# Token stage in halves, five patch groups and two gate sums placed among other stages

### What does this kernel compute?

```python
# x: (32, 3, 96, 96) images, x_txt: (32, 77) ids; every h[b] has 36 + 77 = 113 rows of 192, float32
xn = (x - mu) * rsqrt(var + 1e-5) * ln_w + ln_b          # mu, var over a whole image
tokens = patches(conv1x1(xn)) @ proj_w.T + proj_b + pos   # 36 rows
h = concat(tokens, one_hot(x_txt, 8000) @ table)          # ids outside the table give zeros
h = h + linear_attention(layernorm(h))                    # 12 heads, relu(q), relu(k)
n = layernorm(h)
scores = softmax(mean(n, rows) @ Wg.T)                    # one of 3 experts for each image
h = h + w[sel] * ffn[sel](n)
h = h + learner(layernorm(h))                             # inner weights updated once in each image
h = h + moe(rmsnorm(h))                                   # 4 of 16 experts for each row
```

### Which lines change?

The moments of the image patches are taken by halves of the images. Six patch groups come ahead of the attention, and the other five stand one each behind the first five pairs of it. The row statistics of h for the attention are taken by quarters of the images: the first quarter ahead of the attention, the others inside the first seven pairs. The text ids outside the table point to an added row of zeros, and the masking passes are gone. The gate's means come straight from h as products with the column of reciprocal deviations, sixteen images at a time: the first half behind pair 10 of the attention, the second behind pair 0 of the experts. The learner's weights are prepared behind expert pair 4; the statistics for the learner are taken by halves, one inside the expert stage and one inside the learner's first step. Loops over pairs in the attention and expert stages are written out.

```diff
+PATCHES = (B + GRP - 1) // GRP      # 11
+AHEAD = 6
+QUART = B // 4
+HALF = B // 2
...
 TensorE
+            patch_mean(0)
+            patch_spread(0)
+            pe.wait_ge(S["tok_bias0"], 2)
+            patches(0)
+            patch_bias()
+            patch_mean(1)
+            patch_spread(1)
+            for g in range(1, AHEAD):
+                patches(g)
...
             def att_turn(t, slot):
+                if t == 12:
+                    pe.wait_ge(S["gate0_gm"], 1)
+                if t == 13:
+                    pe.wait_ge(S["gate0_step"], 1)
...
+            def gate0_mean(half):
+                c = slice(half * HALF, (half + 1) * HALF)
+                pe.wait_ge(S["ln_ready"], 5 + half)
+                pe.matmul(bank[0][0:HC, 0:2 * HALF].rearrange("p (k b) -> p k b", k=2), ones[0:N, 0:HC],
+                          shift[:, c].rearrange("p (a b) -> p a b", a=1).broadcast_to([N, 2, HALF]), start=True, stop=False)
+                for j in range(HALF):
+                    b = half * HALF + j
+                    for k in range(2):
+                        ins = pe.matmul(bank[0][0:HC, HALF * k + j:HALF * k + j + 1], h[:, b, k * HC:k * HC + HC],
+                                        rstd[:, b:b + 1], start=False, stop=(j == HALF - 1 and k == 1))
+                ins.then_inc(S["gate0_mean"], 1)
...
+            att_turn(0, 0)
+            for t in range(PAIRS):
+                slot = t % 2
                 att_weights(t, slot)
+                if t > 0:
                     att_fraction(t - 1, 1 - slot)
+                if t + 1 < PAIRS:
                     att_turn(t + 1, 1 - slot)
+                if t >= 2:
                     att_project(t - 2, slot)
                 att_product(t, slot)
+                if t > 0:
                     att_turn_back(t - 1, 1 - slot)
+                if AHEAD + t < PATCHES:
+                    pe.wait_ge(S["att_ksm"], t + 1)
+                    patches(AHEAD + t)
+                if t == 10:
+                    pe.wait_ge(S["att_xTs"], t + 2)
+                    gate0_mean(0)
+                if t == 11:
+                    pe.wait_ge(S["att_xTs"], t + 2)
+                    gate0_logit(0)
             att_fraction(PAIRS - 1, 1)
             att_project(PAIRS - 2, 0)
             att_turn_back(PAIRS - 1, 1)
-            over_pairs(pe, gate0)
...
+            pe.wait_ge(S["att_xTs"], PAIRS)
             ffn_turn(0, 0)
+            att_project(PAIRS - 1, 1)
+            pe.wait_ge(S["load_ffn"], 80)
+            pe.wait_ge(S["gate0_ready"], 1)
+            pe.wait_ge(S["att_h"], PAIRS)
+            for t in range(PAIRS):
+                if t == B // 4:
+                    pe.wait_ge(S["gate0_ready"], 2)
+                ffn(t, t % 2)
+                if t == 0:
+                    pe.wait_ge(S["ffn_xTs"], t + 2)
+                    gate0_mean(1)
+                if t == 1:
+                    pe.wait_ge(S["ffn_xTs"], t + 2)
+                    gate0_logit(1)
+                if t == 4:
+                    pe.wait_ge(S["ffn_xTs"], t + 2)
+                    inner_weights()
...
             ttt_turn(0)
             ttt_query(0)
             ttt_token(0)
+            pe.wait_ge(S["ffn_h"], B)
             ttt_target(0)
...
 VectorE
+            def first_stats(q):
+                for slot in range(2):
+                    dve.wait_ge(S[f"tok_piece{slot}"], 16 * pieces_of(slot, last_group(q)))
+                dve.wait_ge(S[f"gathered{q}"], 16 * QUART)
+                for b in range(QUART * q, QUART * (q + 1)):
+                    ins = V.bn_stats(stats[:, b, :], h[:, b, :])
+                link(ins)
+                finish_stats(QUART * q, QUART * (q + 1))
+
+            patch_stats(0)
+            patch_root(0)
+            patch_stats(1)
+            patch_scale(0)
+            patch_bias()
+            patch_root(1)
+            patch_add(0)
+            patch_scale(1)
+            patch_add(1)
+            patch_scale(2)
+            patch_add(2)
+            patch_scale(3)
+            patch_add(3)
+            first_stats(0)
+            patch_scale(4)
+            patch_add(4)
+            patch_scale(5)
+            patch_add(5)
...
+            for t in range(PAIRS):
+                slot = t % 2
+                att_keys(t, slot)
+                if t > 0:
+                    att_divide(t - 1, 1 - slot)
+                att_query(t, slot)
+                if AHEAD + t < PATCHES:
+                    patch_scale(AHEAD + t)
+                att_sums(t, slot)
+                if t >= 2:
                     att_rest(t - 2, slot)
+                if AHEAD + t < PATCHES:
+                    patch_add(AHEAD + t)
+                if t == 0:
+                    first_stats(1)
+                if t == 3:
+                    first_stats(2)
+                if t == 6:
+                    first_stats(3)
+                if t == 9:
+                    dve.wait_ge(S["att_stat"], HALF // 2)
+                    finish_stats(0, HALF)
+                if t == 10:
+                    gate0_product(0)
+                if t == 11:
+                    gate0_less(0)
+                if t == 13:
+                    gate0_choose(0)
+            normalise(0, 0, S["ffn_xn"], S["att_xT"], PAIRS - 1)
+            normalise(1, 1, S["ffn_xn"], S["att_xT"], PAIRS)
...
+                if t == HALF // 2 + 1:
+                    dve.wait_ge(S["ffn_stat"], HALF)
+                    finish_stats(0, HALF)
             ffn_hT(B - 1, 1)
             ffn_add(B - 1, 1)
+            dve.wait_ge(S["tw_done"], 1)
+            dve.wait_ge(S["ffn_stat"], B)
...
                 if inside:
                     ttt_step(t, weighted)
+                if t == 0:
+                    finish_stats(HALF, B)
```

More of the change, by code:

```diff
@@ L57 @@
[L57 to L61, removed]
@@ L69, in when, with pieces, pieces_of, last_group @@
         eng.wait_ge(sem, n)
[L72 to L82, removed]
+def pieces(g):
+    return min(GRP, B - g * GRP)
+def pieces_of(slot, g):
+    return sum(pieces(x) for x in range(slot, g + 1, 2))
+def last_group(q):
+    return (QUART * q + QUART - 1) // GRP
 def over_fours(eng, step, count):
@@ L144, in build @@
         slots_d = nc.dram_tensor("slots", [SLOTS, RW], F32, kind="Internal").ap()
+        patch_bank = [bank[2 + g % 2] if g < AHEAD else bank[2] for g in range(PATCHES)]
         ycomb_d = nc.dram_tensor("ycomb", [DUMP + PADS * 128, C], F32, kind="Internal").ap()
@@ L194, in build @@
         idxc = sb("idxc", [NW, B], I32)
-        idxm = sb("idxm", [N, B], I32)
+        idxn = sb("idxn", [NW, B], I32)
         dump = sb("dump", [128, PADS])
-        keep = sb("keep", [N, 2, B])
         lnwb = early([128, 2, XW])
@@ L350, in _, with put @@
                 sp.dma_start(dst, src).then_inc(S["load_ttt"], 16)
-            def put(g, slot, count):
+            def put(g):
                 sp.wait_ge(S["tok_sum"], g + 1)
[L355 to L364, removed]
+                for j in range(pieces(g)):
+                    sp.dma_start(h[0:NI, g * GRP + j, :], tok[NI * j:NI * j + NI, g % 2, :])\
+                      .then_inc(S[f"tok_piece{g % 2}"], 16)
+            for g in range(PATCHES):
+                put(g)
+            sp.wait_ge(S["tok_xg"], PATCHES)
             load_rows(w1, f1_d, S["load_ffn"])
@@ L573, in att_xT, with att_values @@
                     .then_inc(S["att_xTs"], 1)
-            def attention(t, slot):
+            def att_values(t):
                 act.wait_ge(S["att_ks"], t + 1)
                 when(act, S["att_prod"], t - 1)
-                nc.scalar.copy(vS[:, slot, :, :, 0:HC].rearrange("p i h c -> p i h c"),
+                nc.scalar.copy(vS[:, t % 2, :, :, 0:HC].rearrange("p i h c -> p i h c"),
                                wide[0][0:N, :, C:2 * C].rearrange("p i (h c) -> p i h c", h=2))\
                     .then_inc(S["att_vs"], 1)
[L582 to L587, removed]
@@ L600, in _, with gate0_exp @@
[L600 to L611, removed]
+            def gate0_exp(half):
+                act.wait_ge(S["gate0_step"], half + 1)
+                c = slice(half * HALF, (half + 1) * HALF)
+                nc.scalar.activation(gsm[:, 1, c].rearrange("p b e -> p (b e)"), gsm[:, 0, c].rearrange("p b e -> p (b e)"),
+                                     ACT.Exp).then_inc(S["gate0_exp"], 1)
@@ new lines, in _ @@
+            att_normalise(0)
+            att_normalise(1)
+            att_xT(0)
+            for t in range(PAIRS):
+                att_values(t)
+                if t + 1 < PAIRS:
+                    att_xT(t + 1)
+                if t > 0:
+                    att_oT(t - 1)
+                if t + 2 < PAIRS:
+                    att_normalise(t + 2)
+                if AHEAD + t < PATCHES:
+                    patch_normalise(AHEAD + t)
+                if t == 12:
+                    gate0_exp(0)
@@ L837, in _ @@
             pe.wait_ge(S["const_ready"], 1)
[L838 to L847, removed]
```

(210 more changed lines are left out.)

268 lines of the change are left out of this document (91 added, 177 removed).

### What did one profiled run look like?

How to read it: one execution, slowest core, us unless ns; L and a number is a source line. 1 busy time by engine, 2 the same in 40 slices (tenths; PEclk the granted TensorE clock), 3 DMA queues, 4 the chain that set the end, 5 groups by cost and what they waited for, 6 DMA issues and landing times.

```text
span 1174.4 us, 20716 instructions
## 1 busy us (share of the span) xinstructions
PE 959.8 (82%) x4948; PEld 715.4 (61%) x4949; DVE 609.5 (52%) x2133; ACT 414.9 (35%) x1018; POOL 408.0 (35%) x458
## 2 busy tenths in 40 slices
PE   0819999789999995899898986379999999999800
PEld 0717888767767774677777765246666666666500
DVE  5453454422222224678868886425555555555446
ACT  2523332332222222465555543223333333333300
POOL 5700000000000002135656665726666666665500
PEclk9969999769999997989979986569999999999955
DMA  8240000000000003801111111322222222222297
GB/s 251 61 133 1 0 1 0 1 1 1 1 0 0 0 1 106 192 21 47 49 48 54 46 49 52 120 55 75 77 77 75 76 76 77 77 76 69 64 259 214
DMA packets 50656, 75.88 MB, mean 65 GB/s; under 512 B 10272, under 2 KB 41292, under 8 KB 50191
## 3 DMA queue, kind: packets, MB, share of 16 engines
q1 hardware_dynamic: 31730, 44.53, 14.6%
q0 software_dynamic: 13824, 27.21, 7.1%
q10 hardware_dynamic: 5056, 3.57, 1.1%
HBM read 43.13 MB, written 31.25 MB: 63 GB/s over the span
## 4 chain that ended last, share of the span: by engine, by line
PE 67%; DVE 13%; DMA 6%; issue 6%; ACT 3%; SPq 3%; POOL 2%; ACTq 0%; DVEq 0%; POOLq 0%
PE bank L1230 8%; PE wide L1004 7%; PE bank L1249 7%; PE wide L1230 7%; PE bank L1022 5%; PE wide L892 4%; DMA out<-inner 3%; PE wide L1140 3%; PE bank L1239 3%; PE bank L1221 2%; SPq L356 2%; PE bank L898 2%; PE bank L941 2%; PE bank L1013 2%; PE bank L1102 1%
## 5 line engine op out<-in xcount | busy, mean ns | idle before, releaser
L491 POOL DMA_INDIRECT ycomb<-inner,dest x128 | 128.8, 1006 | 61.8 <-issue 54.9
L471 POOL DMA_INDIRECT slots<-rows,slot_s x128 | 125.6, 981 | 67.3 <-issue 34.2
L435 POOL MEMSET rows<- 32x4656 f32 x1 | 4.0, 3972 | 392.9 <-DVE stats L1550 392.9
L796 ACT COPY inner<-bank 96x256 f32<-96x256 f32 x128 | 47.1, 368 | 181.7 <-PE bank L1221 181.7
L1249 PE MATMUL bank<-early,inner 97*128 (+1 forms) x512 | 109.0, 335 | 0.7 <-DVE inner L1855 0.7
L500 POOL TENSOR_TENSOR inner<-inner 128x192 f32<-128x192 f32 x128 | 74.3, 581 | 85.9 <-ACT inner L803 53.2
L1230 PE MATMUL bank<-early,inner 97*128 (+1 forms) x256 | 99.2, 510 | 5.7 <-issue 4.7
L1841 DVE COPY inner<-inner 128x1 f32<-128x1 f32 x128 | 19.7, 154 | 155.7 <-PE bank L1230 73.8
L1004 PE MATMUL wide<-rows,xT 97*113 (+1 forms) x256 | 96.5, 500 | 1.7 <-issue 1.7
L1230 PE MATMUL wide<-early,inner 97*128 (+1 forms) x256 | 96.5, 499 | 0.6 <-ACT inner L796 0.6
L1249 PEld LDWEIGHTS bank<-early,inner 97*128 97x128 f32 (+1 forms) x512 | 81.4, 192 | 6.5 <-issue 6.4
(11 more groups left out here) (283 smaller groups left out, 1984.0 us busy)
## 6 DMA issues: line engine op xcount, KB each, us to landing
inner<-slots SPq DMA_DIRECT2D x128, 97.0 KB
inner<-ycomb SPq DMA_DIRECT2D x16, 672.0 KB
early<-in_m SPq DMA_DIRECT2D x1, 4608.0 KB
rows<-in_x SPq DMA_DIRECT2D x4, 864.0 KB, 8.2
rows<-in_f SPq DMA_DIRECT2D x2, 1728.0 KB
out<-inner ACTq DMA_DIRECT2D x16, 168.0 KB
early<-in_m SPq DMA_DIRECT2D x1, 2304.0 KB
slots<-rows,slot_s POOLq DMA_INDIRECT x128, 2.4
```

Of the source, the lines that this page charges most:

```text
L471: G.indirect_dma_start(out=slots_d, out_offset=bass.IndirectOffsetOnAxis(ap=slot_s[:, t, k:k + 1], axis=0), in_=rowbuf[:, slot, k, :], in_ ...
L491: G.indirect_dma_start(out=ycomb_d, out_offset=bass.IndirectOffsetOnAxis(ap=dest[:, slot, :], axis=0), in_=ys[:, slot % 2, :], in_offset=N ...
L796: nc.scalar.copy(xTm[0:HC, slot % 2].rearrange("p h n -> p (h n)"), bank[0][0:HC, 0:256])\
```

### How long did it take before?

| | us |
|---|---|
| median of 3 runs (1179.9 to 1181.19) | 1180.0 |
| profiled execution, its own time | 1176.52 |
| its span | 1174.4 |
| PE busy | 959.8 (82%) |
| PEld busy | 715.4 (61%) |
| DVE busy | 609.5 (52%) |
| ACT busy | 414.9 (35%) |
| POOL busy | 408.0 (35%) |

### What did the forecast say?

TensorE was taken to bound the kernel inside the stages and to wait between them. Terms: -22 + 14.5 + 4 - 6.5 - 8 = -18 us, giving 1162 us, range 1150 to 1172.

### Faster or slower?

The kernel now needs 0.76% more time.

The changed kernel took 1187.83 us as a median of 11 runs (1183.33 to 1195.17), the kernel before 1179.92 us (1175.26 to 1183.94). The ratio is 1.0076, with a 95% interval of 1.0055 to 1.0096: slower, where 1162 us was forecast. The profiled execution took 1188.19 us.

The account below looks back on a forecast made before the run.

Parts of the forecast that it names:

- the price of the five late groups: In the attention: five late groups put 2.20 us each plus a bank wait of about 0.7 onto full TensorE, 14.5 us back.
- The slower side that was named: Ahead of the attention: in-order DVE holds its start near 88 while moved work costs 18.5 us: 1184 us; chance of slower 0.04.
- the gap ahead of it: Ahead of the attention: it begins near 66 us and not 88.3, 22 us saved.
- Row statistics inside the attention: In the attention: three blocks on DVE, about 5.4 us each, mostly fit its idle time; 4 us back.
- The gate: Between attention and experts: one-column products keep some 21 us, 31 of 37.7 us remain, 6.5 us saved.
- The learner's start: Behind the last expert: begins without the 11.11 us wait, pays about 3 us of statistics in its first step; 8 us saved.

### Why was the prediction wrong?

**Main cause, found by undoing it.** The change was slower because the list order of two engines put a wait into each of the five attention pairs that have a late patch group. The late group's normalise stands at the end of ScalarE's list for the pair, behind the copy of the turned output, which TensorE's list has behind the pair's product (in the first pair, behind the copy of the next pair's turned rows); VectorE's scale of the group, which needs this normalise, stands ahead of the pair's own sums, and TensorE's products of the group need the sums read out of their bank. TensorE therefore stood 3.8 to 4.5 us in each of these pairs, 21.1 us together, and the group's products behind the wait ran at a granted clock of 0.50 to 0.54, 3.8 to 4.2 us in place of 2.20. The five pairs took 78.1 us instead of 36.8. With nothing altered but all normalises executed ahead of the attention, they took 50.4 us, and the kernel 1158.68 us, a ratio of 0.985 to the kernel before, where the whole change had 1.008. The Trainium skill, PSUM — Partial Sum Buffer, Engine vs sequencer instructions, says that the queues of ScalarE and VectorE are strictly first in, first out; this trace agrees, as in one such pair the scale waits 3.28 us with the sums' input ready behind it.

**The step that failed: the price of the five late groups.** The prediction put them at 2.20 us of products each plus a wait for their bank of about 0.7, 14.5 us in all. The five pairs became 41.3 us longer. The term priced the products and the bank and took VectorE and ScalarE for idle enough to have their part done in time. By busy time they were (VectorE was busy 23.40 us of 50 there before the change); by the order of their lists they were not. With the normalises ahead, the late groups cost 13.1 us (five pairs of 50.4 us, against 37.3 with all groups ahead of the attention), so the term's size was right for a kernel without the wait. What the term missed is some 27 us, and the forecast was off by 26. That the two agree so well is partly luck: of the other misses, told below, some go one way and some the other.

**The slower side that was named did not come.** It was to be the start of the attention held near 88 us by VectorE's order, for 1184 us in all; that the time measured lies near this number is chance. The attention began at 69.95: the gap ahead of it did close, by 18.4 us where 22 was forecast, for a start at 66. On the way to it, the products of three of the six groups ran at a granted clock of 0.50 to 0.59 and took 3.65 to 4.17 us instead of 2.20, 4.9 us more together; the forecast had priced all of them at 2.20. The in-order danger was the right one at the wrong place.

**Row statistics inside the attention: right.** Three blocks were priced at 4 us together. With all eleven groups ahead of the attention and the blocks left where the change puts them, the pair behind each block was 1.31, 1.06 and 1.06 us longer than the same pair before the change, 3.4 us.

**The gate: right in direction, too dear.** It was priced as 21 us of one-column products in either place, and 6.5 us saved. The traces give +12.4 us in the other eleven pairs, one block of row statistics among it, -35.9 at the hand-over to the experts and +13.1 in the experts: 10.4 us saved. The 2.71 us for 16 product instructions, from which the 21 us were worked out, was taken at a granted clock of 0.50; in the changed kernel the two bursts of 64 took 5.88 us, at 0.95, and 7.01, at 0.78.

**The learner's start: right at the boundary, 8.5 us for 8 forecast.** With its statistics put back ahead of it, the kernel became slower again by some 7 us (ratio 1.0136 for 1.0076). The learner's steps were 6.4 us longer in the profile after than in that before; this was not forecast, and it is not explained here.

### What carries over to other kernels?

Work that is moved into a full stage is priced by where it stands in each engine's list, not by how idle the engine is: for every moved instruction, write down what stands ahead of it on its engine and which engine that waits for, and look for a way back to the engine that must not stop. If a step's input is ready long before, as the patches' moments were here, do the step early and let only the last link of the chain stand among the other work. A wait put into a busy TensorE costs more than its length, since the products behind it may run at half clock: here 21.1 us of waits brought 9.4 us of longer products.

### What was not expected of the hardware?

Two small VectorE instructions took 2.50 and 2.47 us where their neighbours took 0.17. From the timeline of the changed kernel, in the first half's root, while GpSimd adds two tiles (L430):

```profile
17.33 0.17 DVE L1334 TENSOR_TENSOR early<-early 128x16 f32<-128x16 f32 x1
17.40 5.32 POOL L430 TENSOR_TENSOR early<-early 128x1152 f32<-128x1152 f32 x2 [0.28 <-ACT early L520]
17.54 2.50 DVE L1335 SCALAR_TENSOR_TENSOR early<-early 128x16 f32<-128x16 f32 x1
20.07 0.17 DVE L1336 TENSOR_TENSOR early<-early 128x16 f32<-128x16 f32 x1
20.28 2.47 DVE L1337 TENSOR_TENSOR early<-early 128x16 f32<-128x16 f32 x1
```

Before the change the same chain came when GpSimd was back at its gathers, and each step took 0.19 us. Taking the moments by halves moved it under the adds, and made it end some 4.6 us later than at 0.17 us a step. That may be one reason why the attention began at 69.95 and not at the 66 us forecast, beside the groups' products at the lower clock; neither was tried. The Trainium skill, GPSIMD Engine Reference, Specifications, says that GpSimd shares its SBUF interfaces with VectorE, and that VectorE instructions with two SBUF inputs contend for them; this trace agrees: the two adds take 2.61 and 2.63 us, each long instruction has two such inputs and ends with one of the adds, and the short one at 20.07 falls between them.

Long runs of one-column products ran at the lower clock or ended at it, though TensorE hardly stood in them. Windows of the kernel before over its gate, and of the changed kernel over the gate's burst and behind it:

```profile
222.00:241.00 19.00, 18.14 (x110) 17.74 (x110) 1.69 (x7) 12.96 (x28) 0.00 (x0) 0.50 0.00 0
```

```profile
197.00:203.00 6.00, 6.00 (x71) 6.00 (x68) 1.74 (x5) 1.42 (x3) 0.00 (x0) 0.95 0.01 3
203.00:209.00 6.00, 6.00 (x12) 3.22 (x12) 0.94 (x4) 0.00 (x0) 0.00 (x0) 0.50 0.00 0
```

Before, TensorE was busy 18.14 of 19.00 us at 0.50; it had waited 5.69 us ahead of the first of these products, but the clock did not rise again in the 19 us. After, the shorter burst began at the full clock, 0.95 over its 6 us, and the attention's weights behind it ran at 0.50: 5.44 us in place of 2.75.
